# Shared-expert blocks of a fifth batch moved into attention, rank and scatter steps placed earlier

**Trace summary.** The page is one execution under the profiler, slowest core; times in us unless marked ns, Lnnn a source line. Parts: engine busy times, 40 slices in busy tenths (PEclk is TensorE's granted clock), DMA queues, the critical chain, the costliest instruction groups (busy, mean ns, idle before and its releaser), DMA issues.

```text
span 1181.2 us, 24628 instructions
## 1 busy us (share of the span) xinstructions
PE 1112.7 (94%) x6782; PEld 1036.9 (88%) x6783; DVE 562.8 (48%) x1442; ACT 321.0 (27%) x597; POOL 577.5 (49%) x368
## 2 busy tenths in 40 slices
PE   5789999868949999999999999999999999999998
PEld 4689999758949999999999999999999999899997
DVE  4887788774633434343333434333343333343333
ACT  3455455323302222221222222122222222121221
POOL 3552455566567315342405325315489888674400
PEclk9999999869969999999999999999999999999999
DMA  8286469657774444244244243342497996987721
GB/s 303 76 321 230 154 248 390 257 205 291 268 257 132 151 155 154 82 145 159 76 154 155 81 155 132 104 146 90 146 254 199 212 230 162 201 179 162 175 89 45
DMA packets 91208, 210.36 MB, mean 178 GB/s; under 512 B 10416, under 2 KB 10416, under 8 KB 88608
## 3 DMA queue, kind: packets, MB, share of 16 engines
q0 software_dynamic: 27024, 83.57, 25.7%
q1 hardware_dynamic: 48880, 98.51, 24.6%
q10 hardware_dynamic: 15264, 27.79, 6.4%
HBM read 113.76 MB, written 96.08 MB: 178 GB/s over the span
## 4 chain that ended last, share of the span: by engine, by line
PE 69%; POOL 2%; DMA 2%; issue 1%; DVE 0%; SPq 0%; ACT 0%; DVEq 0%; ACTq 0%; POOLq 0%
PE ps L765 39%; PE ps L788 21%; PE ps L753 5%; PE ps L775 3%; POOL sorted_dram L1727 2%; DMA sorted_dram<-xn_all,idx 1%; DMA acc<-y_dram,rows_y 0%; DMA y_dram<-arena 0%; DMA arena<-sorted_dram 0%; DVE tail L1167 0%; DVE acc L1479 0%; DVE arena L1485 0%; ACT tail L939 0%; SPq L550 0%; ACTq L1033 0%
## 5 line engine op out<-in xcount | busy, mean ns | idle before, releaser
L765 PE MATMUL ps<-slots,tail 128*128 (+1 forms) x3120 | 533.9, 326 | 0.0
L765 PEld LDWEIGHTS ps<-slots,tail 128*128 128x128 f32 x3120 | 499.9, 189 | 0.0
L788 PE MATMUL ps<-slots,tail 128*128 (+1 forms) x1170 | 290.5, 393 | 6.1 <-DVE tail L1167 6.1
L788 PEld LDWEIGHTS ps<-slots,tail 128*128 128x128 f32 x1170 | 216.8, 189 | 44.5 <-DVE tail L1167 6.8
L939 ACT ACTIVATE tail<-ps 128x512 fp32r<-128x512 f32 (+2 forms) x276 | 140.7, 558 | 298.2 <-PE ps L753 277.7
L1801 POOL CAST slots<-raw 128x4352 fp32r<-128x4352 f32 x16 | 62.9, 3934 | 307.1 <-PE ps L788 292.3
L1167 DVE TENSOR_TENSOR tail<-ps,tail 128x512 fp32r<-128x512 f32 (+2 forms) x276 | 165.6, 639 | 61.8 <-ACT tail L939 61.5
L1473 DVE SCALAR_TENSOR_TENSOR arena<-arena,weight,ps 128x352 f32<-128x352 f32 x106 | 61.5, 580 | 269.1 <-ACT arena L1029 269.1
L1845 POOL DMA_INDIRECT acc<-y_dram,rows_y x96 | 148.8, 1550 | 54.1 <-issue 30.6
L1029 ACT ACTIVATE arena<-ps 128x352 f32<-128x352 f32 x130 | 60.3, 464 | 412.6 <-PE ps L765 412.6
L1803 POOL TENSOR_TENSOR slots<-raw,slots 128x4352 fp32r<-128x4352 f32 x16 | 153.5, 9592 | 1.4
(11 more groups left out here) (169 smaller groups left out, 846.8 us busy)
## 6 DMA issues: line engine op xcount, KB each, us to landing
y_dram<-zeros SPq DMA_DIRECT2D x14, 2048.0 KB, 14.0
arena<-sorted_dram SPq DMA_DIRECT2D x106, 264.0 KB, 2.7
y_dram<-arena ACTq DMA_DIRECT2D x106, 256.0 KB, 2.1
raw<-w POOLq DMA_DIRECT2D x14, 1408.0 KB
raw<-w POOLq DMA_DIRECT2D x28, 256.0 KB
arena<-xn_dram SPq DMA_DIRECT2D x24, 256.0 KB, 4.4
sorted_dram<-zeros SPq DMA_DIRECT2D x17, 264.0 KB, 3.1
acc<-x SPq DMA_DIRECT2D x8, 512.0 KB, 8.6
```

The source lines that it names most:

```text
L765: mm = pe.matmul(bank, a[:, c, :], slots[:, bass.ds(off + at, INNER)], start=c == 0 and part == 0 and w == 0, stop=c == KC - 1 and part == 1)
L788: mm = pe.matmul(ps_y[j % 2], a[:, c, :], slots[:, bass.ds(off + at, D)], start=c == 0 and part == 0 and w == 0, stop=c == HC - 1 and part ...
```

**Timings so far.**

| what | value |
|---|---|
| median of 3 runs | 1188.9 us (1187.2 to 1188.9) |
| profiled execution, own time | 1183.1 us |
| its span in the profile | 1181.2 us, mean granted clock 0.975 |
| TensorE matmul busy | 1112.7 us (94%) |
| VectorE, GpSimd, ScalarE busy | 562.8, 577.5, 321.0 us |
| chain of waits that ended last | TensorE 69%, GpSimd 2%, DMA 2%, issue 1% |

**Task.**

```python
# x: (8, 256, 512), ctx: (8, 256, 512); D = 512
h = layernorm(x)
q = h @ W_qkv.T[:, :512]
s = coef * einsum('bsd,bnd->bsn', q, ctx)          # 256 keys for each of 256 queries
s = where(s < 54th_largest(s), -inf, s - max(s))
x = x + (softmax(s) @ ctx) @ W_o.T

h = layernorm(x).reshape(2048, 512)
p = softmax(h @ gate_w.T)                          # 16 experts
w, ids = top_k(p, 6);  w = w / w.sum()
y = sum over the 6 chosen experts e of w_e * swiglu(h, w13[e], w2[e])      # inner 352
y = y + swiglu(h, sw13, sw2)                       # shared expert, inner 704 = two sets of 352
x = x + y
```

**Patch.**

- INSIDE goes from 4 to 5: the two shared blocks of batch 4 run in the iterations of attention, and the bridge has six blocks instead of eight.
- The rank products of batch i-3 and the positions made of them move from the later part of iteration i to its beginning. For batches 0 to 5 they write to another PSUM bank (6, which the shared gate product uses), for the last two to banks 3 and 2, and they wait for other signals.
- GpSimd issues the first six scatters of batch i-3 at an iteration's beginning, before it splits a context tile, and the other six behind that split. The wait for the previous batch's scatters to land is gone. Behind attention, two scatters of batch 5 come ahead of the last root of the layer norm.
- The ranks of batch 6 come before the bridge's third token transposition, those of batch 7 before the bridge's block 2; the logits of batch 7 come before the gate product of block 1.
- Twelve of the sixteen pads, instead of all, come ahead of the first two routed loads; the others, the load of expert 1's weights and the spare pad follow them.
- The row numbers for the final gather are made in pieces in the first routed blocks instead of in the bridge, and GpSimd waits for them before it splits the weights of expert 1.

```diff
@@ -44,7 +44,7 @@
...
 ROUTED = TOKENS * TOPK // P + EXPERTS
-INSIDE = 4
+INSIDE = 5
 FIRST = TILES - INSIDE * TPB
@@ -55,6 +55,7 @@
...
 OUT_BEHIND = 4
+EARLY_PADS = 12
 FILLS = BATCH - 1
@@ -71,6 +72,7 @@
...
 LOWEST = -3.0e38
+ROW_PARTS = 0, 2, 5, 8, 8
 SENTINEL, TAKEN = -1.0, -2.0
@@ -280,8 +282,9 @@
...
         ps_sht = tokens_in_bank[2][:, 0:HC, :]
-        ps_rank = ps[:, 2, HPAD:HPAD + TPB * EXPERTS].rearrange("p (t e) -> p t e", e=EXPERTS)
-        ps_tot = ps[:, 2, HPAD + TPB * EXPERTS:HPAD + (TPB + 1) * EXPERTS]
+        rank_at = [(6, INNER)] * (BATCH - 2) + [(3, 0), (2, HPAD)]
+        ps_rank = [ps[:, bank, at:at + TPB * EXPERTS].rearrange("p (t e) -> p t e", e=EXPERTS) for bank, at in rank_at]
+        ps_tot = [ps[:, bank, at + TPB * EXPERTS:at + (TPB + 1) * EXPERTS] for bank, at in rank_at]
         ps_tab = ps[0:1, 2, 0:3 * ROUTED]
@@ -362,6 +365,7 @@
...
         padded = sem("padded")
+        spare_padded = sem("spare_padded")
         rank_mm = sem("rank_mm")
@@ -530,6 +534,7 @@
...
             sp.wait_ge(probs_ready, TILES)
+            sp.wait_ge(xn2_stored[(BATCH - 2) % XN2S], 16 * len(range((BATCH - 2) % XN2S, BATCH - 1, XN2S)))
             load_block(2, xn2_v, INSIDE * TPB + 2, 0)
@@ -538,14 +543,14 @@
...
             sp.wait_ge(pads_ready, 1)
-            for e in range(EXPERTS):
+            def pad(e):
                 row = sp.value_load(pad_tab[0:1, e:e + 1], min_val=e * REGION, max_val=e * REGION + TOKENS)
                 sp.dma_start(sorted_dram[bass.ds(row, P), :], zeros).then_inc(padded, 16)
-            for m in range(1, UNROLL):
-                sp.dma_start(sorted_dram[bass.ds(row + m * P, P), :], zeros).then_inc(padded, 16)
-            sp.wait_ge(w_ready, 1 + READY)
-            sp.dma_start(raw[:, 0:W13], w13_v[:, 1, :]).then_inc(set2_in, 16)
-            load_down(raw[:, W13:WSET], w2_v, 1, set2_in)
+                return row
+
+            for e in range(EARLY_PADS):
+                pad(e)
+
             def row_of(n):
@@ -558,13 +563,22 @@
...
             sp.wait_ge(tables_ready, 1)
-            sp.wait_ge(padded, 16 * (EXPERTS + UNROLL - 1))
+            sp.wait_ge(padded, 16 * EARLY_PADS)
             sp.wait_ge(y_filled, 16 * 2 * FILLS)
...
                     load_sorted(g * UNROLL + j, j, first=True)
+            for e in range(EARLY_PADS, EXPERTS):
+                row = pad(e)
+            sp.wait_ge(w_ready, 1 + READY)
+            sp.dma_start(raw[:, 0:W13], w13_v[:, 1, :]).then_inc(set2_in, 16)
+            load_down(raw[:, W13:WSET], w2_v, 1, set2_in)
+            for m in range(1, UNROLL):
+                sp.dma_start(sorted_dram[bass.ds(row + m * P, P), :], zeros).then_inc(spare_padded, 16)
+
+            sp.wait_ge(padded, 16 * EXPERTS)
 
@@ -572,6 +586,7 @@
...
                 load_group(g)
+            sp.wait_ge(spare_padded, 16 * (UNROLL - 1))
             used = load_used(sp)
@@ -704,6 +719,8 @@
...
                     reached(pe, shid_ready, s)
+                if t == 0:
+                    reached(pe, rank_taken, b)
                 for c in range(KC):
@@ -747,6 +764,7 @@
...
                     pe.wait_ge(shid_ready, 2 * INSIDE)
+                    pe.wait_ge(rank_taken, BATCH - 2)
                 else:
@@ -779,6 +797,8 @@
...
                     pe.wait_ge(x1_ready, TILES)
+                    if n == 1:
+                        pe.wait_ge(rank_taken, BATCH - 1)
                 else:
@@ -793,16 +813,19 @@
...
                 reached(pe, rank_taken, b)
-                reached(pe, rexp_ready, b + 1)
-                if inside(b + 1):
-                    reached(pe, sht_lo_ready, 2 * (b + 1) + 1)
+                if b < BATCH - 2:
+                    reached(pe, shid_ready, 2 * min(b + 1, INSIDE))
+                elif b == BATCH - 2:
+                    reached(pe, x1_ready, TILES)
                 else:
+                    reached(pe, rexp_ready, b + 1)
                     reached(pe, sy_added, 2 * INSIDE)
-                pe.matmul(ps_rank[:, 0, :], upper[:, :], sel[:, 0, :], start=True, stop=True)
-                pe.matmul(ps_rank[:, 1, :], upper[:, :], sel[:, 1, :], start=True, stop=False)
-                pe.matmul(ps_rank[:, 1, :], ones[:, :], sel[:, 0, :], start=False, stop=True)
+                rank, tot = ps_rank[b], ps_tot[b]
+                pe.matmul(rank[:, 0, :], upper[:, :], sel[:, 0, :], start=True, stop=True)
+                pe.matmul(rank[:, 1, :], upper[:, :], sel[:, 1, :], start=True, stop=False)
+                pe.matmul(rank[:, 1, :], ones[:, :], sel[:, 0, :], start=False, stop=True)
                 for t in range(TPB):
-                    mm = pe.matmul(ps_tot, ones[:, :], sel[:, t, :], start=t == 0, stop=t == TPB - 1)
+                    mm = pe.matmul(tot, ones[:, :], sel[:, t, :], start=t == 0, stop=t == TPB - 1)
                 mm.then_inc(rank_mm, 1)
@@ -839,6 +862,8 @@
...
                     transpose_probs(i - 1)
+                if within(i - 3):
+                    ranks(i - 3)
                 if within(i - 2):
@@ -859,8 +884,6 @@
...
                     transpose_x(i + 2)
-                if within(i - 3):
-                    ranks(i - 3)
                 if within(i - 2):
@@ -889,13 +912,13 @@
...
             transpose_x2(BATCH - 1, 1)
+            ranks(BATCH - 2)
             block_transpose(2, 0)
+            logits(BATCH - 1)
             gate_up(1, 1, 0)
-            ranks(BATCH - 2)
-            logits(BATCH - 1)
             down(0, 0, 0)
+            ranks(BATCH - 1)
             bridge(2)
-            ranks(BATCH - 1)
             bridge(3)
@@ -1131,14 +1154,13 @@
...
             tokens_hi(2, 2)
+            router_exp(BATCH - 1)
             gate_silu(1)
-            router_exp(BATCH - 1)
             for n in range(2, FIRST):
...
                 gate_silu(n)
-                if n >= 3 and n < 7:
-                    next_hi_piece(n - 3)
+                next_hi_piece(n - 2)
             act.wait_ge(y_filled, 16 * 2 * FILLS)
@@ -1295,17 +1317,15 @@
...
                     dve.wait_ge(rank_mm, b + 1)
-                    if within(b + 1):
-                        dve.wait_ge(lg_mm, b + 2)
                     kstep.order()
-                    kstep.did(dve.tensor_tensor(posn[:, :, :], ps_rank, posbase[:, :].unsqueeze(1).broadcast_to([P, TPB, EXPERTS]),
+                    kstep.did(dve.tensor_tensor(posn[:, :, :], ps_rank[b], posbase[:, :].unsqueeze(1).broadcast_to([P, TPB, EXPERTS]),
                                                 ALU.add))
...
                     kstep.order()
-                    dve.tensor_tensor(posbase[:, :], posbase[:, :], ps_tot, ALU.add).then_inc(rank_taken, 1)
+                    dve.tensor_tensor(posbase[:, :], posbase[:, :], ps_tot[b], ALU.add).then_inc(rank_taken, 1)
                     kstep.did(dve.tensor_tensor(posn[:, :, :], posn[:, :, :], sel[:, :, :], ALU.mult))
@@ -1377,15 +1397,23 @@
...
                     lo(pt[1], ps_pt, pt[0], pt_hi, i, pt_lo)
+                if within(i - 3):
+                    positions(i - 3, 0)
+                    positions(i - 3, 1)
                 if within(i):
...
                     first_round(i)
+                if within(i - 3):
+                    positions(i - 3, 2)
                 if inside(i - 2):
...
                     top_round(i, 1)
+                if within(i - 3):
+                    positions(i - 3, 3)
+                if within(i):
                     top_round(i, 2)
@@ -1417,21 +1445,13 @@
...
                     ln1_stats(i + 3)
-                if within(i - 3):
-                    positions(i - 3, 0)
-                    positions(i - 3, 1)
                 if within(i - 2):
...
                     top_max(i, 6, 1)
-                if within(i - 3):
-                    positions(i - 3, 2)
                 if within(i):
                     masked_probs(i)
-                if within(i - 3):
-                    positions(i - 3, 3)
-                if within(i):
                     sum_inverse(i)
@@ -1562,8 +1582,8 @@
...
             tokens_lo(2, 2)
+            iteration(BATCH + 1)
             hidden(1)
-            iteration(BATCH + 1)
             add_tile(0, 0, INSIDE * TPB)
@@ -1578,8 +1598,9 @@
...
             step.did(dve.tensor_scalar(nblk1[:, :], nblk[:, :], 1.0, None, ALU.max))
+            next_lo_piece(0)
             front(3, 3)
-            next_lo_piece(0)
+            next_lo_piece(1)
             add_tile(2, 2, INSIDE * TPB + 2)
@@ -1607,7 +1628,7 @@
...
             front(4, 0)
-            next_lo_piece(1)
+            next_lo_piece(2)
             add_tile(3, 3, INSIDE * TPB + 3)
@@ -1625,28 +1646,26 @@
...
             front(5, 1)
-            next_lo_piece(2)
+            next_lo_piece(3)
             add_tile(4, 0, INSIDE * TPB + 4)
...
             shape = [P, half_t * TOPK, EXPERTS - 1]
-            for half in range(2):
-                part = idx[:, half * half_t:(half + 1) * half_t, :].rearrange("p t k -> p (t k)")
+
```

(57 more changed lines are left out.)

**Forecast.** TensorE was taken to bound nearly all of the kernel, with only the first routed block's start movable: 11.3 us less in GpSimd's chain, 4 us paid back, net 7.3 us, giving 1181.6 us, between 1176 and 1189.

**Effect.** Change in run time: +1.9%.

The changed kernel takes 1211.62 us in the median (1202.16 to 1213.43, 4 runs) against 1188.05 us before (1185.77 to 1188.9, 4 runs): a ratio of 1.0193, 95% interval 1.0161 to 1.0225. It is 1.9% slower, where 0.6% faster was forecast, and outside the range of 1176 to 1189 us.

A forecast was written before the change was run, and what follows sets the result against it.

The forecast's parts named there:

- Attention ends about 4 us later, and the moved blocks otherwise fill idle time: In attention's iterations on TensorE: two blocks leaving the bridge delay attention's end about 4 us, the rest filling idle time.
- GpSimd's chain loses the gaps of 3.75 and 3.52 us ahead of batches 6 and 7: In GpSimd's scatter chain: the gaps of 3.75 and 3.52 us before batches 6 and 7 go away.
- The gain forecast for the whole scatter chain, 11.3 us: In GpSimd's chain: 11.3 us less from the lost gaps and batch 5's earlier start, before 4 us are paid back.
- Batch 5 starts some 4 us earlier through its first two scatters: In GpSimd's chain: batch 5 starts some 4 us earlier through its first two scatters and the earlier ranks.
- TensorE's idle wait before the first routed block grows to some 16 us: On TensorE before the first routed block: the idle wait for its tokens grows from 10.93 us to some 16 us.
- The last ranks follow attention's end: At attention's end: the last root and last ranks hang on it, so its 4 us delay is paid back.
- The pads and the later split of expert 1's weights stay hidden: Pads and the later split of expert 1's weights: both should stay hidden, with no time given for them.
- Slower, by way of added blocks that delay VectorE's chain by 12 us or more: Two attention iterations: VectorE's chain delayed 12 us or more, expert 1's weights late, about 1194 us; slower overall had chance 0.15.
- The sum that was forecast, 7.3 us: Whole kernel: net gain of 7.3 us, from 11.3 us less in GpSimd's chain and 4 us paid back by attention.

**Why the prediction was wrong.**

The main cause of the 1.9% is the order in GpSimd's queue. The change puts all twelve scatters of a batch ahead of the 0.7 us root of the second layer norm, which before had only a context split ahead of it. The root then starts 6.4 us after its variance is ready (at 179.89 instead of 173.50 us in one iteration), ScalarE stands idle for 6.74 us before it applies the norm, with the router's exponential and the SiLU of the shared block queued behind it, and TensorE waits 14.5 us in four waits for the shared block's hidden tile and 7.5 us for the choice of experts that it ranks. With the root alone moved ahead of the second six scatters the kernel took 1184.71 us instead of 1211.62, and with the root computed on VectorE and every scatter left in place 1185.32 us. So the root's place in the queue costs some 27 us, more than the whole difference of 23.6 us.

Point by point, each step of the forecast first:

- Attention ends about 4 us later, and the moved blocks otherwise fill idle time: this step failed. The last iteration begins 27 us later. The 4 us are near what blocks and early ranks cost together without the queued root: with the root ahead, the last iteration began 11.5 us later than before, and 6.9 of those were lost ahead of iteration 2, where the change puts nothing new; 4.6 us remain. The blocks by themselves cost less than was forecast: with them moved and the old order kept, it began 6.3 us later, 5.4 of them lost in the same early place, which leaves 0.9 us. What was left out is that the prediction followed the scatters through GpSimd's queue and not the one small instruction behind them. The diff has that exchange in it, and the root's consumer is ScalarE's norm, with other work behind it.
- GpSimd's chain loses the gaps of 3.75 and 3.52 us ahead of batches 6 and 7: held. The changed kernel issues its last 34 scatters at 0.3 us gaps, with no longer one. The gain forecast for the whole scatter chain, 11.3 us, came once the root wasn't queued: from the start of the last iteration to the last scatter are 76.9 us before, 71.8 us in the changed kernel and 65.9 us with the root ahead.
- Batch 5 starts some 4 us earlier through its first two scatters: those two went ahead. The other ten stand behind the last root, which waited 13.52 us for the variance of batch 7. That costs little of the end: with the root on VectorE all twelve went out in a row, but the first scatter of batch 6 then waited 13.04 us for its row numbers, and the last scatter came 64.0 us behind the start of the last iteration instead of 65.9. The twelve early pads go out over 16.25 us from 343.09 us and so end with the last scatter, at about 359 us.
- TensorE's idle wait before the first routed block grows to some 16 us: wrong by its own terms. The forecast's own terms give 13.0 us, namely 10.93, and 9.4 us by which the bridge ends earlier, less the 7.3 us by which the tokens come earlier. (The two blocks, at 4.1, 2.2 and 0.5 us each, are 13.6 us and not 13.4, a slip that changes nothing.) Measured were 12.1 us, and 12.5 us with the root ahead.
- The last ranks follow attention's end: they did, and the earlier place of the ranks within an iteration added a wait. The rank product now stands at the head of TensorE's iteration and waits for a choice of experts that was itself late (7.52 us); with the root ahead those waits are 2.1 and 1.7 us.
- The pads and the later split of expert 1's weights stay hidden: failed for what shares the queue with them. The load of expert 1's weights waits for the fourth weight piece, which with six bridge blocks stands behind the copies of the first routed block's tokens. The sync queue stood still for 7.1 us, TensorE waited 4.72 us for the third routed block, and its clock fell in the wait: the gate product behind it took 5.75 us instead of 4.09, at a granted clock of 0.53. With the root ahead the mean granted clock from 355 to 380 us, around that wait, was 0.86, against 1.00 with the piece also moved ahead of those copies. The loss goes with the six bridge blocks: from the first routed block to the end the kernel before took 833.2 us, the one with only the blocks moved 841.3 and the one with only the new order 836.0. Moving the piece ahead took the kernel with the root ahead from 1184.71 to 1176.61 us.
- Slower, by way of added blocks that delay VectorE's chain by 12 us or more: the direction was among the rivals, with the wrong agent. The blocks by themselves, with the old order, gave 1190.90 us; the new order by itself, with the blocks left in the bridge, gave 1198.03 us. These are 3.0 and 10.1 us over the kernel before, so some 10 of the 23.6 us come only with both. By the profiles about 6 of them fall in the one iteration in which the shared blocks of the fifth batch meet the queued root: it takes 24.0 us before, 27.0 with the blocks, 25.5 with the order and 34.5 with both. VectorE was idle, not loaded, in the lost time: it waited for ScalarE, which waited for GpSimd.

The sum that was forecast, 7.3 us, lies between what the design gave once the root wasn't queued, and what it gave with a second repair: 3.2 us were measured with the root ahead (1184.71 against 1187.89 us, interval of the ratio 0.9949 to 1.0008, not clear of the noise), and 12.4 us with the weight piece early too (1176.61 against 1188.97 us).

Of the 29.1 us between the profiled spans, 5.8 fall ahead of iteration 2, where the traces of both programs have the same instructions on every engine, and the kernels with the root ahead and with the blocks alone lost 6.9 and 5.4 us there. The section on the hardware shows what they are. That they are chance and none of the change's isn't shown: the five profiles with five batches inside all lost 3.9 us or more there, the one with the order alone 1.6 us.

**What to carry to other kernels.**

When a train of DMA issues moves in an engine's queue, look at each small instruction that it passes, and ask who waits for it and what stands behind that waiter in its own queue: here 0.7 us of root behind 15 us of scatters held up three engines. Read the wait at the far end back through each engine's timeline until one is found that was busy with something nobody needed yet. And when fewer blocks stand between a producer and its consumer, check every wait that used to be covered by the blocks removed, the waits of a DMA queue too, since one blocked entry there holds back all loads behind it.

**What the runs showed of the hardware.**

A VectorE operation that meets a large product of GpSimd can be held until that product ends, and less than a microsecond decides whether it is. GpSimd's product of 2240 columns takes about 5 us in each kernel. VectorE's timeline of the changed kernel, the two masked products of a batch (0.49 us is their usual time):

```profile
63.16 0.49 DVE L1254 SCALAR_TENSOR_TENSOR arena<-arena,thr 128x256 f32<-128x256 f32 x1
63.57 0.08 DVE L1254 DVE_READ_ACCUMULATOR arena<-arena,thr 128x1 f32 x1
63.57 5.26 DVE L1254 SCALAR_TENSOR_TENSOR arena<-arena,thr 128x256 f32<-128x256 f32 x1
```

and GpSimd's:

```profile
63.58 4.97 POOL L1753 TENSOR_TENSOR slots<-raw,slots 128x2240 fp32r<-128x2240 f32 x1 [2.88 <-ACT slots L962]
```

In the kernel before, GpSimd's product begins at 64.42 us, 0.12 us after both masked products, and the largest stretch there is a small operation of 1.60 us:

```profile
63.82 0.48 DVE L1232 SCALAR_TENSOR_TENSOR arena<-arena,thr 128x256 f32<-128x256 f32 x1
...
67.88 1.60 DVE L1179 TENSOR_SCALAR negm<-mv 128x2 f32<-128x2 f32 x1
```

With the root ahead the same product took 5.20 us, with the blocks alone 5.16 us, and TensorE waited for the residual behind it (3.3, 4.7 and 4.6 us in the lists of waits). The Trainium skill, SBUF — State Buffer, section SBUF: two separate sides, calls the port pair that the two engines share an exclusive lock, held for the whole instruction by whichever operation starts first, where VectorE's has two inputs in SBUF and GpSimd's reads SBUF; the trace agrees on the hold, with 5.26 us for an operation of 0.49, and can't say which was first, as the two starts are 0.01 us apart. What moves GpSimd's product is the load of its weights: ScalarE, which prepares its input, waited for that load until 62.19 us before and until 61.36 us in the changed kernel. No run here moved the product to isolate this, and that it explains the spread of the kernel before (1180.59 to 1192.73 us over 23 runs) is only argued.
